# Two gathered-sum passes: rows as three bf16 parts, summed by three bf16 matmuls a tile

### What is the reference?

```python
agg = jax.ops.segment_sum(x[src], dst, num_segments=n)      # 32 wide
h = relu(agg @ W_l_in.T + b_l_in + x @ W_r_in.T)            # 64 wide
agg2 = jax.ops.segment_sum(h[src], dst, num_segments=n)
x = layernorm(x + agg2 @ W_l_out.T + b_l_out + h_root_term) # then the attention layer
```

### What does the change do?

The node table `x` is cut into three bf16 parts during set-up (ScalarE casts, GpSimd subtracts), and the parts, 96 bf16 values a row, are stored to a DRAM table. The stage that makes `y` cuts `y` likewise, span by span, and stores a second such table beside the float32 one. Both passes gather rows of 192 bytes from these tables in place of 128 bytes, make the tail's one-hots in bf16, and sum a tile by three bf16 matmuls into the same PSUM sums. The cuts that the passes made themselves at their start are gone, and so are the 32 gathers that set-up issued ahead. Some buffers of set-up move into other tiles.

```diff
 # set-up
-                pool.wait_ge(turned_used, 2)
-                for i in range(EARLY):
-                    for t in range(ST):
-                        ...
-                        pool.indirect_dma_start(
-                            out=gath[:, i, t, 0:F], out_offset=None, in_=x, ...
+                pool.wait_ge(x_cut, 1)
+                pool.tensor_tensor(x_left, flat_nodes, parts[:, :, 0:F], ALU.subtract).then_inc(x_less, 1)
+                pool.wait_ge(x_cut, 2)
+                pool.wait_ge(x_less, 1)
+                pool.tensor_tensor(x_left, x_left, parts[:, :, F:2 * F], ALU.subtract).then_inc(x_less, 1)
...
                 act.wait_ge(offset_made, 1)
                 act.activation(dst_v[:, 0:T1], ...)
+                act.wait_ge(x_less, 2)
+                act.activation(parts[:, :, 2 * F:3 * F], x_left, ACT.Copy).then_inc(x_cut, 1)
+                ...
+                act.dma_start(x_dram.rearrange("(c p k) f -> p c (k f)", p=P, k=K),
+                              parts[:, :, :].rearrange("p (c k) f -> p c (k f)", k=K)).then_inc(x_stored, 16)
+                ...
+                act.wait_ge(x_stored, 16)
 # segment_sum_pass
-                    for i in range(EARLY if store else 0, slots):
+                    for i in range(slots):
...
-                                out=gath[:, s, t, 0:F], out_offset=None, in_=table_dram,
+                                out=rows_in(s, t), out_offset=None, in_=table_dram,
...
-                            m = pe.matmul(slot_sums(i, t // K), gath[:, i % SLOTS, t, 0:F],
-                                          onehot[:, i % 2, t, :], start=(t % K == 0), stop=(t % K == K - 1))
+                            for part in range(3):
+                                m = pe.matmul(slot_sums(i, t // K), rows_in(i % SLOTS, t)[:, part * F:(part + 1) * F],
+                                              marks[:, i % 2, t, :], start=(t % K == 0 and part == 0),
+                                              stop=(t % K == K - 1 and part == 2))
...
-                    if not store:
-                        for part in range(3):
-                            for h, rows in enumerate(halves):
-                                ...
-                                act.activation(parts[:, rows, part * F:(part + 1) * F], values[:, rows, :], ACT.Copy)
...
 # the stage that makes y: ScalarE casts (cut), GpSimd subtracts (take_off), and on the sync queue
+                    sp.wait_ge(y_low, g + 1)
+                    sp.dma_start(ys_dram[chunks.start * GROUP:chunks.stop * GROUP, :]
+                                 .rearrange("(c p k) f -> p c (k f)", p=P, k=K),
+                                 parts[:, chunk_rows(g), :].rearrange("p (c k) f -> p c (k f)", k=K))
...
-        segment_sum_pass("sum_x", x, flat_nodes, flat_rest, Plan(head, 0, head.first_blocks), True)
+        segment_sum_pass("sum_x", x_dram, flat_nodes, Plan(head, 0, head.first_blocks), True)
-        segment_sum_pass("sum_y", y_dram, flat_rest, None, Plan(head, head.first_blocks, HB), False)
+        segment_sum_pass("sum_y", ys_dram, flat_rest, Plan(head, head.first_blocks, HB), False)
```

More of the change, by code:

```diff
@@ L258, in build @@
     y_dram = nc.dram_tensor("y_scratch", (NCH * GROUP, F), F32, kind="Internal").ap()
+    x_dram = nc.dram_tensor("x_parts", (NCH * GROUP, 3 * F), BF16, kind="Internal").ap()
+    ys_dram = nc.dram_tensor("y_parts", (NCH * GROUP, 3 * F), BF16, kind="Internal").ap()
     fs_dram = nc.dram_tensor("fs_scratch", (NCH * GROUP, ROW), F32, kind="Internal").ap()
@@ L343, in build @@
                           for i in range(2))
+        early = whole.enter_context(ExitStack())
+        parts = sb("parts", [P, NK, 3 * F], BF16, early)
         with ExitStack() as ctx:
@@ L353, in build @@
             pid_i = sb("pid_i", [P, 1], I32, ctx)
-            dst_col = sb("dst_col", [P, G, K], F32, ctx)
-            win_f = sb("win_f", [1, G], F32, ctx)
-            w_rows = sb("w_rows", [HID, 3, HID], F32, ctx)
+            gath_flat = gath[:, :, :, :].rearrange("p s t f -> p (s t f)")
+            dst_col = gath_flat[:, 0:G * K].rearrange("p (g k) -> p g k", k=K)
+            win_f = gath_flat[0:1, G * K:G * (K + 1)]
             lead = sb("lead", [P, BEFORE * GROUP // P], I32, ctx)
-            trail = sb("trail", [P, (SROWS + 1) * GROUP // P], I32, ctx)
-            linear = sb("linear", [F + 1, 2, HID], F32, ctx)
             around_set = new_sem(ctx, "around_set")
@@ L371, in build @@
             seen = [scratch[:, at:at + G * K].rearrange("p (g k) -> p g k", k=K) for at in (steps_end, LONG)]
-            bad_row = sb("bad_row", [1, P], F32, ctx)
+            bad_row = gath_flat[0:1, G * (K + 1):G * (K + 1) + P]
             ps_t = ctx.enter_context(nc.psum_tensor("ps_t", [P, 16, P], F32))
@@ L378, in build @@
             assert CLASS_COLUMNS <= 2 * ST * WINDOW
-            limit_row = sb("limit_row", [1, HT], F32, ctx)
+            at = steps_end + 3 * HT
+            limit_row, at = scratch[0:1, at:at + HT], at + HT
+            trail, at = scratch[:, at:at + (SROWS + 1) * K].bitcast(I32), at + (SROWS + 1) * K
+            linear, at = scratch[0:F + 1, at:at + 2 * HID].rearrange("p (w q) -> p w q", w=2), at + 2 * HID
+            w_rows, at = scratch[0:HID, at:at + 3 * HID].rearrange("p (w q) -> p w q", w=3), at + 3 * HID
+            assert at <= COUNTS
+            x_left = table_a[:, 2 * CLASS_COLUMNS:2 * CLASS_COLUMNS + NK * F].rearrange("p (a f) -> p a f", f=F)
             start_row = e_tab[0:1, :, :, :].rearrange("p g k h -> p (g k h)")[:, CLASS_COLUMNS:CLASS_COLUMNS + HT]
@@ L414, in build @@
             x_loaded = new_sem(ctx, "x_loaded")
+            x_cut, x_less, x_stored = (new_sem(ctx, n) for n in ("x_cut", "x_less", "x_stored"))
             w_loaded = new_sem(ctx, "w_loaded")
@@ L518, in _ @@
                 act.dma_start(w1_twice[F:HID, :], w1).then_inc(w_loaded, 16)
+                act.wait_ge(x_loaded, 32)
+                act.activation(parts[:, :, 0:F], flat_nodes, ACT.Copy).then_inc(x_cut, 1)
                 act.wait_ge(rows_ready, 1)
                 nothing = zero_col[0:3 * F, 0:1]
-                act.activation(table_a[0:3 * F, 2 * CLASS_COLUMNS:],
-                               nothing.to_broadcast([3 * F, NCH * GROUP - 2 * CLASS_COLUMNS]), ACT.Copy)\
+                act.activation(table_a[0:3 * F, 2 * CLASS_COLUMNS + NK * F:],
+                               nothing.to_broadcast([3 * F, NCH * GROUP - 2 * CLASS_COLUMNS - NK * F]), ACT.Copy)\
                    .then_inc(zeroed, 1)
+                act.wait_ge(x_less, 1)
+                act.activation(parts[:, :, F:2 * F], x_left, ACT.Copy).then_inc(x_cut, 1)
                 act.wait_ge(within_ready, 1)
@@ L545, in _ @@
                    .then_inc(checked, 1)
+                act.wait_ge(x_less, 2)
+                act.activation(parts[:, :, 2 * F:3 * F], x_left, ACT.Copy).then_inc(x_cut, 1)
+                act.wait_ge(x_cut, 3)
+                act.activation(table_a[0:3 * F, 2 * CLASS_COLUMNS:2 * CLASS_COLUMNS + NK * F],
+                               nothing.to_broadcast([3 * F, NK * F]), ACT.Copy).then_inc(zeroed, 1)
+                act.dma_start(x_dram.rearrange("(c p k) f -> p c (k f)", p=P, k=K),
+                              parts[:, :, :].rearrange("p (c k) f -> p c (k f)", k=K)).then_inc(x_stored, 16)
                 act.wait_ge(w_loaded, 15 * 16)
                 act.wait_ge(columns_loaded, len(CLASSES) * 16)
+                act.wait_ge(x_stored, 16)
             @block.vector
@@ L778, in build, with segment_sum_pass @@
         PADS = ST - real_tiles(NS - 1)
-        def segment_sum_pass(tag, table_dram, values, carry, plan, store):
+        def segment_sum_pass(tag, table_dram, values, plan, store):
             done = plan.blocks[-1]["tile"] + plan.blocks[-1]["tiles"]
@@ L803, in segment_sum_pass, with rows_in @@
                 gathered = by_slot[tag]
+                marks = onehot[:, :, :, :].rearrange("p w t q -> p (w t q)").bitcast(BF16)[:, 0:2 * ST * WINDOW]\
+                    .rearrange("p (w t q) -> p w t q", w=2, t=ST)
+                def rows_in(s, t):
+                    return gath[:, s, t, 0:3 * F // 2].bitcast(BF16)
                 def slot_sums(i, g):
@@ L812, in product_of @@
                     return ps_c[2][:, 0, 0:3 * F] if read and j % 2 else ps_d[:, 0:3 * F]
-                opened, padded, cells_made, counted, kept, cut, less, multiplied, summed_up, windowed, \
+                opened, padded, cells_made, counted, kept, multiplied, summed_up, windowed, \
                     head_added, onehot_ready, summed, tail_added, turned, placed, quarter_used, distant, lent_ready = map(sem, (
-                        "opened", "padded", "cells_made", "counted", "kept", "cut", "less", "multiplied",
+                        "opened", "padded", "cells_made", "counted", "kept", "multiplied",
```

(61 more changed lines are left out.)

11 lines of the change are left out of this document (1 added, 10 removed).

### Where does the old version spend its time?

One profiled execution on the slowest core, in us unless ns is written; L12 is line 12 of the kernel. 1 busy time (PEld: TensorE's weight loads), 2 busy tenths in 40 slices (PEclk: granted clock), 3 DMA queues, 4 the chain that ended last, 5 costly groups with the idle time before them and its releaser, 6 DMA issues. The chain is left out here.

```text
span 5558.6 us, 79597 instructions
## 1 busy us (share of the span) xinstructions
PE 3401.2 (61%) x26497; PEld 2451.1 (44%) x26497; DVE 2548.8 (46%) x7531; ACT 2756.5 (50%) x7419; POOL 2883.1 (52%) x2913
## 2 busy tenths in 40 slices
PE   5777877777677677677413555555555555555465
PEld 3444444444344444445312444444444444444354
DVE  8655543333311111112303655656555555656576
ACT  5665655555433333334100655556556655555574
POOL 4655554444344444443573456655555655555524
PEclk9888888888777777778655666667667666667677
DMA  3433443333455455455311222223222322222221
GB/s 94 161 142 151 169 157 126 141 136 150 152 180 186 157 170 191 162 169 169 81 34 44 69 67 66 65 64 72 63 62 69 70 65 67 64 63 66 64 55 36
DMA packets 294490, 592.94 MB, mean 107 GB/s; under 512 B 121210, under 2 KB 205364, under 8 KB 286169
## 3 DMA queue, kind: packets, MB, share of 16 engines
q1 hardware_dynamic: 203920, 515.15, 26.9%
q0 software_dynamic: 88192, 72.56, 8.2%
q10 hardware_dynamic: 1969, 0.10, 0.0%
HBM read 384.60 MB, written 202.94 MB: 106 GB/s over the span
## 5 line engine op out<-in xcount | busy, mean ns | idle before, releaser
L897 ACT ACTIVATE scratch<-sum_x_ps_c 128x600 bf16<-128x600 f32 (+7 forms) x1003 | 774.8, 827 | 545.5 <-PE sum_x_ps_c L934 369.9
L834 POOL DMA_INDIRECT gath<-in_x,src_idx x620 | 665.1, 1073 | 660.5 <-PE sum_x_ps_s L987 472.4
L1945 POOL DMA_INDIRECT scratch<-fs_scratch,src_idx x728 | 717.8, 986 | 457.9 <-issue 457.6
L834 POOL DMA_INDIRECT gath<-y_scratch,src_idx x540 | 521.7, 966 | 602.9 <-PE sum_y_ps_s L987 428.7
L2154 DVE SCALAR_TENSOR_TENSOR scratch<-ps_e,attn_sb 128x128 f32<-128x128 f32 x784 | 188.2, 283 | 1055.7 <-remote 778.2
L934 PE MATMUL sum_x_ps_c<-e_tab,scratch 128*128 128x300 bf16 (+7 forms) x2006 | 531.2, 354 | 208.4 <-ACT scratch L897 126.6
L1987 PE MATMUL ps_e<-fdw,scratch 128*128 128x66 f32 x3136 | 457.6, 294 | 287.2 <-issue 285.9
L1987 PEld LDWEIGHTS ps_e<-fdw,scratch 128*128 128x128 f32 x3136 | 462.0, 218 | 318.3 <-issue 301.3
L2073 ACT ACTIVATE scratch<-scratch,bias,weight 128x32 f32<-128x32 f32 x1360 | 491.7, 401 | 214.9 <-issue 124.8
L1009 DVE TENSOR_SCALAR e_tab<-scratch 128x1300 bf16<-128x1300 f16 (+13 forms) x1024 | 446.9, 448 | 298.9 <-PE sum_x_ps_c L934 174.6
L897 ACT ACTIVATE scratch<-sum_y_ps_c 128x750 bf16<-128x750 f32 (+1 forms) x224 | 177.8, 798 | 714.7 <-PE sum_y_ps_c L934 358.7
(11 more groups left out here) (341 smaller groups left out, 6855.8 us busy)
## 6 DMA issues: line engine op xcount, KB each, us to landing
count_scratch<-scratch SPq DMA_DIRECT2D x58, 3200.0 KB
scratch<-count_scratch SPq DMA_DIRECT2D x232, 800.0 KB
onehot<-rel_scratch SPq DMA_DIRECT2D x196, 256.0 KB
scratch<-in_edge_attr_2x SPq DMA_DIRECT2D x390, 128.0 KB
fdw<-fd_scratch SPq DMA_DIRECT2D x392, 33.0 KB
scratch<-fs_scratch,src_idx POOLq DMA_INDIRECT x728
gath<-in_x,src_idx POOLq DMA_INDIRECT x652
gath<-y_scratch,src_idx POOLq DMA_INDIRECT x540
```

The lines of the kernel that those rows point to most:

```text
L834: pool.indirect_dma_start(out=gath[:, s, t, 0:F], out_offset=None, in_=table_dram, in_offset=bass.IndirectOffsetOnAxis(ap=src_idx[:, g, k: ...
L897: act.activation(to, ps_c[u % pairs][:, :, 0:q].rearrange("p h (d a) -> p h a d", d=d), ACT.Copy).then_inc(kept, 1)
L1945: pool.indirect_dma_start(out=rows_of(m)[:, t, :], out_offset=None, in_=fs_dram, in_offset=bass.IndirectOffsetOnAxis(ap=src_idx[:, g, k:k ...
```

### How fast was the old version?

| what | value |
|---|---|
| time, median of 3 runs | 5526.9 us (5521.93 to 5532.63) |
| profiled execution | 5560.59 us, its span 5558.6 us |
| PE busy / PEld / DVE / ACT / POOL over the span | 61% / 44% / 46% / 50% / 52% |
| first work of sum_x / of the stage that makes y | 64.5 us / 1436.9 us |
| tail matmuls of sum_y, first to last | 1523.3 to 2617.4 us |
| gathers from x: ahead of sum_x (L450) / in it (L834) | 32 / 620, about 0.96 us each on POOL |
| gathers from y (L834) | 540, about 0.96 us each on POOL |
| products with the parts (L963), sum_x / sum_y | 5800 / 7200 matmuls |
| idle of PE before L963 in sum_y put down to the cast of y (L865) | 13.3 us |
| idle of PE in sum_x put down to the evictions (L897) | 126.6 us before L934, 62.4 us before L963 |

### What did the forecast say?

TensorE was taken as the busiest engine in both passes. Savings of 15 us in sum_x, 7 us in sum_y and 8 us at the ends made 30 us less: 5497 us, range 5440 to 5565 us.

### Did it help?

Change in run time: +1.3%.

| kernel | median of its runs, us | lowest to highest, us |
|---|---|---|
| before | 5537.77 | 5497.06 to 5548.02 |
| after | 5606.3 | 5588.9 to 5625.61 |

The ratio is 1.0133, with a 95% interval of 1.0106 to 1.016: the change makes the kernel slower by some 1.3%; the two medians lie 68.5 us apart. The forecast was 5497 us.

A forecast was written before the change was run, and what follows sets the result against it.

The forecast's parts named there:

- The ends, "8 us less": Set-up about 5 us longer (gathers lost, store gained), sum_y no longer waiting 13 us for casts: together 8 us less.
- 35 ns less a tile: Tail tiles of both passes: three bf16 matmuls take 180 ns where one float32 matmul took 215 ns.
- Wider rows alone should cost nothing: Tail gathers in sum_x and sum_y: POOL's gathers have room in both, so wider rows add 0 us.
- TensorE bounds the passes: TensorE is the busiest engine in both passes: 347 of 450 us in sum_x, 359 of 500 us in sum_y.
- The counter-case: Instruction supply paces TensorE: sum_y about 65 us longer, 15 us saved elsewhere, 5577 us; slower by over 0.2% given 0.30.

### Why was the prediction wrong?

The main cause of the slower kernel is the making of the tables, with the gathers that it pushed out of set-up, which was forecast to be nearly free at the ends: run alone, with both passes gathering and summing as before, it cost 50.6 us of the 75.1 us that the change costs on that chip (the kernel before took 5475.3 us, the making alone 5525.89 us, the whole change 5550.44 us). The interval of its ratio, 1.0056 to 1.0126, makes it 31 to 69 us. The rest is lost in the passes, where the three matmuls were to gain 22 us and cost about as much.

**The ends, "8 us less".** This is the step that failed most: 8 us less were forecast, and some 50 us more were measured. It had set-up 5 us longer, for a store in the place of the gathers, and sum_y 13 us sooner without its casts. By the stages of the kernel before and of the preparation alone on one chip:

- Set-up ended 10.8 us later: the first matmul of sum_x started at 79.1 in place of 68.3 us. The gathers taken from its end were worth 11 us there: taken from the kernel before alone, they let set-up end at 57.0 in place of 68.3 us. So the tables cost some 22 us of set-up. About 12 us of these are two subtractions of GpSimd, 7.11 and 6.81 us long, during which a cast of VectorE took 6.62 in place of 0.69 us and another 6.26 in place of 0.18 us. With the subtractions left out, set-up ended 12 us sooner. The forecast looked at the engines that do the new work and did not ask whom they hold up. The Trainium skill ("SBUF — State Buffer", section "Who interferes with whom") says that a port pair which VectorE and GpSimd share is an exclusive lock. The trace agrees: the long cast ended 0.55 us after the first subtraction, the short one 0.05 us after the second. The other 10 us are the last cast, the store and the wait for it, as far as the timeline tells: no run took them away.
- The 32 gathers that left set-up were not counted again. They went to the start of sum_x, where GpSimd had been idle. Its opening (first matmul to first store of counts) became 16.6 us longer with the same matmuls, and 20 us of idle time put down to issue stood in it, where the kernel before had none. The kernel before with nothing changed but these gathers shows the same price at another place: its opening stayed at 29.8 us, but behind it TensorE made 183 matmuls in 38 us where it had made 302, and the 11 us won in set-up were gone (a ratio of 1.0007, 0.999 to 1.0023). In both kernels the slow stretch ended 3 to 5 us after the last of the 32 gathers was issued.
- The stage that makes `y` became 9.6 us longer, since the last span's casts, subtractions and second store stand between the last activation of the dense layers and the first gather: 15.8 us in place of 7.2 us. The forecast had no term for it.
- The wait for the casts of `y` at the start of sum_y (12.5 us) did go away, and a wait of 16.2 us for the first load of counts stood in its place. The load is issued on the sync queue behind the last store of the parts, 11.8 us after TensorE fell idle; in the kernel before it was issued 2.3 us after. So this wait is for the most part the longer stage of the last point as TensorE sees it, and nothing of the forecast 13 us was left.

**"35 ns less a tile".** The bf16 matmul was sized well: fifteen of 128 columns took 1.01 us, which is 56 ns each behind a first of 219 ns, against 60 ns forecast. The float32 tile was sized too high: sixteen records took 1.72 us, which is 95 ns each behind a first of 297 ns, so 190 and not 215 ns a tile, and some 20 ns saved in place of 35. Against the preparation alone, TensorE's busy time fell by 8 us in sum_x (at a granted clock of 0.85 in place of 0.88) and by 26 us in sum_y, where 27 and 25 us were forecast. What turned the sign is another thing: its idle time with no cause shown rose by 31 and 34 us. The forecast had such a loss for sum_y alone, 18 us, and none for sum_x, for which it gave no reason. In the end the passes became about 22 us longer in place of 22 us shorter. Two comparisons show it: three matmuls on wide rows against one float32 matmul on narrow rows, 24.6 us on one chip; three on narrow rows against one on wide rows, 20.4 us on another. The width stands the other way round in the two, so it cancels in their mean if the two effects add. The sign is surer than the size: the four runs of each kernel spread by 10 to 34 us, and the ratios taken across the two chips put the same step at 2 us on wide rows (1.0133 against 1.0130) and at 38 us on narrow ones (1.0161 against 1.0091).

**"Wider rows alone should cost nothing."** This held as far as the scatter lets it be seen. The same two comparisons leave 2 us for the width. With rows of 128 bytes and the three matmuls kept, the kernel was no faster (a ratio of 1.0161, 1.0133 to 1.0189) than with rows of 192 bytes (1.0133, 1.0089 to 1.0177).

**"TensorE bounds the passes."** This held too. With one bf16 matmul in place of three the kernel took 134 us less, 50 ns for each matmul left out in sum_x and 64 ns in sum_y. Yet by the two comparisons above one float32 matmul of this shape costs the kernel less time than the three bf16 matmuls, though its busy time is longer.

**The counter-case**, 5577 us by the supply of instructions, came nearer the time than the forecast, and for the passes it named the right kind of loss. But it had sum_y 65 us longer and 15 us saved elsewhere, and the profiles show otherwise: sum_y 11.5 us longer in all, sum_x behind its opening 34.9 us longer, and set-up, opening and the stage that makes `y` longer by 11.5, 15.7 and 9.9 us. That its time came nearer owes much to luck.

**What stays open** is why TensorE issues slowly. At the start of sum_x the gathers bring it on, as the kernel before with its gathers moved shows; the waits do not name by what they hold TensorE back. In the rest of the passes, where the three matmuls added 31 and 34 us of such idle time, no run took the gathers away. That the supply of instructions is behind it was argued and is not shown.

### What carries over to other kernels?

A change that moves work "to where there is room" has to be priced at the stage's ends, and with the engines that the new work holds up: here two subtractions on GpSimd cost VectorE 12 us, and where a wait of 12.5 us was removed another of 16.2 us stood, since the work that caused it had only moved to the end of the stage before. Gathers taken out of one stage must be entered in the next: 11 us gained in set-up were lost again at the start of sum_x. And where an engine paces a stage in many short instructions, price a swap by the time that leaving some of them out takes off the kernel (50 to 64 ns here), not by busy time alone.

### What did the hardware show that was not expected?

A VectorE cast of 128x72 values stands in the trace with 6.26 us in place of 0.18 us, and nothing but the timeline of GpSimd shows that it was held up: the wait counts as busy time of VectorE.

While GpSimd issues gathers without a break, TensorE may issue its matmuls one by one, with gaps of 0.4 to 2.6 us and no wait shown: from 1544 to 1578 us at the start of sum_y, idle for 28 of these 34 us, and in the opening of sum_x, where pairs of matmuls that followed each other at 0.70 us came 1.4 to 4.2 us apart. The kernel before had the stretch in sum_y too, and none at the start of sum_x, where its gathers had been issued ahead. The gathers do not slow TensorE at once: in the opening of the changed kernel they were issued from 77 us on, and the pairs kept their 0.70 us until 95 us. The queue that carries instructions moved 3.70 MB in 226 packets of 16 KB over the span, at 0.3% of the DMA engines' time, so its volume alone does not explain it. The Trainium skill ("Runtime: NRT & Kernel Launch", section "Instruction fetch mechanics") says that instructions come in blocks of 16 KiB which are fetched ahead. The packets agree in size, and no run here shows whether a late block is what TensorE waits for.
